# Keys copied into PSUM for the slot weights, and one shared chunk between the batches instead of two

**Profiler page.** How to read it: one execution, slowest core, us unless ns; L and a number is a source line. 1 busy time by engine, 2 the same in 40 slices (tenths; PEclk the granted TensorE clock), 3 DMA queues, 4 the chain that set the end, 5 groups by cost and what they waited for, 6 DMA issues and landing times.

```text
span 656.9 us, 13356 instructions
## 1 busy us (share of the span) xinstructions
PE 586.8 (89%) x3456; PEld 470.8 (72%) x3457; DVE 461.1 (70%) x1311; ACT 324.0 (49%) x633; POOL 446.6 (68%) x464
## 2 busy tenths in 40 slices
PE   2976988888889999999998999999999999999960
PEld 2655666665655999999995999999995656566630
DVE  3546688888756879766774567677475698769765
ACT  8474866665553545555542555555552144262422
POOL 1003777777777777777777777777764777777773
PEclk9988899998997999999999999999999999999995
DMA  8962666661113678877754688888866123121122
GB/s 242 352 134 52 138 157 148 145 145 52 50 53 92 179 231 238 231 228 216 230 157 140 185 232 228 244 232 232 228 196 210 52 53 99 53 82 52 52 64 64
DMA packets 124605, 101.32 MB, mean 154 GB/s; under 512 B 15334, under 2 KB 114494, under 8 KB 124094
## 3 DMA queue, kind: packets, MB, share of 16 engines
q1 hardware_dynamic: 63766, 48.41, 27.8%
q0 software_dynamic: 14336, 29.39, 15.4%
q10 hardware_dynamic: 46464, 23.07, 12.2%
HBM read 52.58 MB, written 48.23 MB: 153 GB/s over the span
## 4 chain that ended last, share of the span: by engine, by line
PE 67%; DVE 8%; issue 7%; POOL 6%; ACT 6%; DMA 5%; SPq 1%; POOLq 0%; DVEq 0%; ACTq 0%
PE GU L814 16%; PE OT L834 12%; PE XT L803 6%; POOL arena L512 6%; PE HT L823 6%; PE OT L616 4%; PE GU L595 3%; DMA arena<-os_dram,gslots 3%; PE GU L596 3%; PE GU L874 2%; PE GU L875 2%; PE XT L883 2%; ACT x1r L962 2%; PE GU L745 1%; PE OT L610 1%
## 5 line engine op out<-in xcount | busy, mean ns | idle before, releaser
L507 POOL DMA_INDIRECT xs_dram<-x1r,slots x224 | 226.4, 1011 | 123.5 <-issue 67.8
L512 POOL DMA_INDIRECT arena<-os_dram,gslots x224 | 218.2, 974 | 77.7 <-issue 65.6
L814 PE MATMUL GU<-wgu_sb,arena 128*128 x704 | 120.7, 314 | 0.1
L814 PEld LDWEIGHTS GU<-wgu_sb,arena 128*128 128x128 f32 x704 | 105.2, 190 | 1.4 <-issue 0.7
L834 PE MATMUL OT<-wd_sb,arena 88*128 x704 | 94.0, 276 | 1.7 <-ACT ol L1088 1.7
L1492 DVE TENSOR_TENSOR mlpw_sb<-GU,mlpw_sb 128x352 f32<-128x352 f32 x88 | 46.1, 524 | 66.9 <-ACT mlpw_sb L1078 60.2
L1088 ACT ACTIVATE ol<-OT 128x512 f32<-128x512 f32 x88 | 52.5, 597 | 81.8 <-PE OT L834 81.8
L834 PEld LDWEIGHTS OT<-wd_sb,arena 88*128 88x128 f32 x704 | 85.5, 192 | 3.1 <-issue 2.1
L1554 DVE SCALAR_TENSOR_TENSOR x_all<-arena,wk,x_all 128x128 f32<-128x128 f32 x224 | 66.4, 346 | 11.0 <-DMA arena<-os_dram,gslots 9.1
L1078 ACT ACTIVATE mlpw_sb<-GU 128x352 f32<-128x352 f32 x88 | 40.7, 463 | 48.4 <-PE GU L814 48.4
L1167 ACT ACTIVATE key<-GU 128x512 f32<-128x512 f32 x44 | 26.2, 597 | 71.1 <-PE GU L875 71.1
(11 more groups left out here) (206 smaller groups left out, 895.9 us busy)
## 6 DMA issues: line engine op xcount, KB each, us to landing
arena<-xs_dram SPq DMA_DIRECT2D x352, 64.0 KB
os_dram<-ol ACTq DMA_DIRECT2D x88, 256.0 KB
xs_dram<-ol SPq DMA_DIRECT2D x16, 512.0 KB
wgu_sb<-wgu_dram SPq DMA_DIRECT2D x1, 5632.0 KB
xs_dram<-x1r,slots POOLq DMA_INDIRECT x224
arena<-os_dram,gslots POOLq DMA_INDIRECT x224
wd_sb<-wd_dram SPq DMA_DIRECT2D x1, 2816.0 KB
x_all<-x_dram SPq DMA_DIRECT2D x8, 256.0 KB, 5.7
```

The lines of the kernel that those rows point to most:

```text
L507: g.indirect_dma_start(out=xs[b], out_offset=bass.IndirectOffsetOnAxis(ap=slots[:, t * K + k:t * K + k + 1], axis=0), in_=x1r[:, t, :], in ...
L512: return g.indirect_dma_start(out=gbuf[:, g_ % 2, t - SETS[g_][0], k, :], out_offset=None, in_=os[batch_of(t)], in_offset=bass.IndirectOff ...
L814: ins = mm(GU[:, 2 * r + i // 2, (i % 2) * 2 * I:(i % 2 + 1) * 2 * I], xg[:, r, i * P:(i + 1) * P], wgu_sb[:, bass.ds(at[i], 2 * I)], star ...
```

**Old kernel.**

| What | Value |
|---|---|
| time, median of 3 runs | 661.56 us (659.67 to 663.29) |
| profiled execution: time / span | 658.77 us / 656.9 us |
| PE busy | 586.8 us, 89% |
| DVE busy | 461.1 us, 70% |
| GpSimd (POOL) busy | 446.6 us, 68% |
| ACT busy | 324.0 us, 49% |
| chain that ended last | PE 67%, DVE 8%, issue 7%, POOL 6%, ACT 6%, DMA 5% |

**Task.**

```python
def _mlp(x, gw, uw, dw):
    return jax.nn.silu(x @ gw.T) * (x @ uw.T) @ dw.T
...
rw = _route(x, gate_w, gate_bias)          # 8 of 64 experts per token, weights sum to 2.5
expert_out = jax.vmap(lambda gw_, uw_, dw_: _mlp(x, gw_, uw_, dw_))(Wg, Wu, Wd)
routed = jnp.einsum('eth,te->th', expert_out, rw)
shared = _mlp(x, Sg, Su, Sd)
...
x = _layernorm(x + _L0_attn_ref(x, ...), axis=-1)
x = _layernorm(x + _L0_ffn_ref(x, ...), axis=-1)
```

**Modification.** ACT copies the keys of eight token tiles (128 x 512) into the PSUM bank `MI`, four times in all, and `slot_weights` reads them there. The first copy stands ahead of ACT's first quad. The loops of ACT and DVE over the quads in which slots are weighed are written out. One shared chunk runs between the batches and five behind batch 1.

```diff
-SH_A, SH_B = 2, 4
+KT = 8
+SH_A, SH_B = 2, 3
...
+        s_keyp = sem("s_keyp")
...
+        def keys_in_psum():
+
+            return MI[:, :].rearrange("p (t e) -> p t e", e=E)
...
-            def first_quads(b):
+            def copy_keys(j):
+
+                n = TFIRST[1]
+                act.wait_ge(s_gslot, 1 if KT * (j + 1) <= n else 2 if KT * (j + 1) <= n + TILES[1] // 2 else 3)
+                if j == 0:
+                    act.wait_ge(s_sc, NC)
+                else:
+                    act.wait_ge(s_wk, 3 * KT * j - 2)
+                hi = min(NST, (j + 1) * KT)
+                f(keys_in_psum()[:, 0:hi - j * KT, :], key[:, j * KT:hi, :], ACT.Copy).then_inc(s_keyp, 1)
+
+            def first_quads(b, weighed_to):
                 take_quad_x(Q0[b], 0)
                 take_quad_x(Q0[b] + 1, 1)
                 expert_silu(Q0[b], 0)
-                for u in range(UN):
-                    quad(b, Q0[b] + u, u)
-                with act.Fori(Q0[b] // UN + 1, Q0[b + 1] // UN - 1) as i:
+                for q in range(Q0[b], weighed_to):
+                    quad(b, q, q % UN)
+                    if q and q % (2 * KT) == 0:
+                        copy_keys(q // (2 * KT))
+                if weighed_to == Q0[b + 1] - UN:
+                    return
+                with act.Fori(weighed_to // UN, Q0[b + 1] // UN - 1) as i:
                     for u in range(UN):
                         quad(b, i * UN + u, u)
...
-            first_quads(0)
+            copy_keys(0)
+            first_quads(0, Q0[1] - UN)
             last_quads(0)
...
-            first_quads(1)
+            first_quads(1, 2 * NST)
...
-            def slot_weights(t, n):
-
-
-                one = bass.ds(t, 1)
-                v.tensor_tensor(wt3, bc(key[:, one, :], P, K, E),
-                                bc(keys[:, one, :].rearrange("p a k -> p k a"), P, K, E),
-                                ALU.is_equal).then_inc(s_wk, 1)
+            def slot_weights(t):
+
+
+                n = 3 * t
+                if t % KT == 0:
+                    dve.wait_ge(s_keyp, t // KT + 1)
+                v.tensor_tensor(wt3, bc(keys_in_psum()[:, t % KT, :].unsqueeze(1), P, K, E),
+                                bc(keys[:, t, :].unsqueeze(2), P, K, E), ALU.is_equal).then_inc(s_wk, 1)
...
             def weighed(b, lo, hi):
 
-                with dve.Fori(lo // UN, hi // UN) as i:
-                    for u in range(UN):
-                        quad(b, i * UN + u, u)
-                        if u % 2:
-                            slot_weights(i * WT + u // 2, i * (3 * WT) + 3 * (u // 2))
+                for q in range(lo, hi):
+                    quad(b, q, q)
+                    if q % 2:
+                        slot_weights(q // 2)
```

More of the change, by code:

```diff
@@ L1508, in _ @@
             wt3 = wtab[:, :].rearrange("p (k e) -> p k e", e=E)
-            def slot_weights(t, n):
-                one = bass.ds(t, 1)
-                v.tensor_tensor(wt3, bc(key[:, one, :], P, K, E),
-                                bc(keys[:, one, :].rearrange("p a k -> p k a"), P, K, E),
-                                ALU.is_equal).then_inc(s_wk, 1)
+            def slot_weights(t):
[4 more added lines that the diff above has]
+                                bc(keys[:, t, :].unsqueeze(2), P, K, E), ALU.is_equal).then_inc(s_wk, 1)
                 dve.wait_ge(s_wk, n + 1)
-                v.tensor_tensor(wt3, wt3, bc(rw[:, one, :], P, K, E), ALU.mult).then_inc(s_wk, 1)
+                v.tensor_tensor(wt3, wt3, bc(rw[:, t, :].unsqueeze(1), P, K, E), ALU.mult).then_inc(s_wk, 1)
                 dve.wait_ge(s_wk, n + 2)
-                v.tensor_reduce(wk[:, bass.ds(t * K, K)], wt3, AX_X, ALU.add).then_inc(s_wk, 1)
+                v.tensor_reduce(wk[:, t * K:(t + 1) * K], wt3, AX_X, ALU.add).then_inc(s_wk, 1)
                 dve.wait_ge(s_wk, n + 3)
@@ L1623, in _ @@
                 if q % 2:
-                    slot_weights(q // 2, 3 * (q // 2))
+                    slot_weights(q // 2)
                 if q == 2:
```

**Effect.** Slower: a run takes 0.59% more time than it did.

The changed kernel takes 665.79 us (664.02 to 667.37, 6 runs) against 661.42 us for the kernel before in runs beside it: ratio 1.0059, 95% interval 1.0039 to 1.0080. The medians differ by 4.4 us, and the ratio says 0.6% slower. The forecast was 661.4 us, with a range of 658.0 to 665.0 us.

A forecast was written before the change was run, and what follows sets the result against it. PE paces the expert quads and GpSimd's batch 1 gathers set the end, so batch 1's end counts. Batch 0 ending 3.4 us later against a 3.6 us gain sums to -0.2 us: 661.4 us, range 658.0 to 665.0.

The forecast's parts named there:

- The wait delays batch 0 by 3.4 us: Start of batch 0: ACT's first quad starts 4.7 us later behind the key copy; 0.5 and 0.8 us come back.
- One chunk less between the batches saves 3.6 us: Between the batches: with one shared chunk, batch 1's first transpose could start at 357.6 us instead of 361.24, 3.6 us gained.
- GpSimd's idle time of 5.17 us holds the later gathers of batch 0: Before batch 1's gathers at 504.63 us: GpSimd's 5.17 us of idle time absorbs batch 0's gathers starting 3.4 us later.
- The loads of batch 1 aren't what its first transpose waits for: Start of batch 1: faster scatters may start its loads earlier, but its first transpose does not wait for them; no gain counted.
- The later dense stage costs nothing: Behind batch 1: the moved chunk delays the dense stage some 3.5 us, but DVE waits 2.42 us there and GpSimd ends last.
- The other way out, 665.5 us: Whole kernel: batch 0's late start counts in full, PE's clock or longer instruction streams add; about 665.5 us; slower by over 0.5%: 0.20.

**Why the prediction missed.**

The main cause of the loss is the wait of the first key copy. The copy stands ahead of the first quad of batch 0 in ACT's program and waits for DVE's gather slots, so ACT, and PE behind it, stand still for over 5 us at the start of a stage that PE bounds for 130 us. The wait added alone to the kernel before gave 666.51 us against 662.03 (ratio 1.0088, 1.0062 to 1.0114). With the copy moved behind the first quad, all else of the change kept, the kernel took 660.28 us (0.9978, 0.9960 to 0.9995). The forecast had this wait and sized it too small. It missed because it set a gain of 3.6 us between the batches against it, of which the trace shows 0.55 us, and held that GpSimd's idle time would take up the late gathers of batch 0.

- **The wait delays batch 0 by 3.4 us: right mechanism, too small.** The forecast took 4.7 us for the late start, less 0.5 us for DVE's own slots and 0.8 us for a load that PE waited for. In the trace, from the end of the slots to DVE's first product it is 5.3 us more than before (217.48 us became 222.29 while the slots came 0.53 us earlier). PE had idled 5.42 us, and its first gate-up multiplication took 2.56 us instead of 1.46; that 1.1 us was named only as a risk. The loads did give back about 1 us: the delay of the gate-up multiplications was 5.60 us at the fifth quad (230.49 - 224.89) and 4.63 us at the eighth (239.39 - 234.76). Batch 0's last output multiplication began 4.08 us late.
- **One chunk less between the batches saves 3.6 us, so that batch 1 comes 0.2 us early: this failed.** The forecast added a down stage of 1.95 us and an addition of 0.7 us to the end of the first chunk's hidden product; its terms make 357.4 us, not the 357.6 us that it used, a difference that matters little. It priced them at the speed at which PE ran in the kernel before. In the changed kernel's trace PE ran at half clock from batch 0's last output multiplication on (granted clock 0.50 from 352.9 to 358.5 us), and the stretch from there to batch 1's first gate-up multiplication took 13.80 us instead of 14.35. With two chunks again and the wait in place it took 17.44 us, also at half clock: the chunk is worth 3.64 us there, and the clock takes 3.09 us back (17.44 - 14.35). Batch 1's last output multiplication thus began 3.20 us late (497.90 against 494.70 us). One chunk alone in the kernel before gave 661.88 us (ratio 1.0005, 0.9989 to 1.0021), with half clock in the same place, again at the start of batch 1, and 14.37 us for the stretch. So the sum lost most of the gain that it had set against the wait.
- **GpSimd's idle time of 5.17 us holds the later gathers of batch 0: this failed too.** The forecast set 5.17 us of idle time against a delay of 3.4 us. But the gathers of batch 0 began 5.26 us late (359.60 against 354.34 us): to the 4.08 us came 0.92 us by which the last output multiplication itself was longer at half clock. The last of them was at 507.48 us instead of 498.52, since GpSimd also waited 3.27 and 3.73 us among them, where it had waited 2.06 and 0.75 us before. Batch 1's first gather then came behind them, 4.10 us late, not behind its own stores, and the third waited 2.26 us more for a landing. The last gather was 5.68 us late, so in the trace some 2.5 us came on top of batch 1's own 3.20 us. With two chunks and the wait, batch 1 ended later (501.06 us) and GpSimd again stood idle, 6.15 us, ahead of its first gather. The dense stage's weights are loaded in the same stretch, from 489.88, 499.13 and 506.83 us; whether these loads slow the landings is not shown, as no run tried it.
- **The loads of batch 1 aren't what its first transpose waits for: it held in the changed kernel, where batch 0 was late and PE at half clock.** There they began at 353.24 us and the transpose at 364.73 us waited for DVE. With the copy moved, batch 0 ended 3.27 us earlier (349.63 us), the loads began at 355.07 us and PE waited 1.28 us for one.
- **The later dense stage costs nothing: held, though the stage came later than the 3.5 us of the forecast.** It began 8.3 us later (526.03 against 517.70 us), and GpSimd still came last; DVE still waited 0.90 us there for a gathered row, instead of 2.42 us.
- **The other way out, 665.5 us, by a late start that counts in full and a slower clock, came closest.** Slower by over 0.5% had a chance of 0.20. Both of its causes show in the trace, but the number is in part luck: it did not have GpSimd's queue.

In the changed kernel the granted clock was 0.82 of full speed in the 15 us from 217 us, behind PE's 5.42 us of idle time, against 1.00 before, and the eight multiplications ran 1.75 times as long (2.56 / 1.46). TensorE: Matmul & The Clock Gate of the Trainium skill, section Part 1: The HAM clock gate, lists 1.2 GHz for an idle TensorE and 2.4 GHz for a busy one. The trace agrees there.

What stays open: the kernel with the copy moved was 1.75 us faster than before (660.28 against 662.03 us). Whether the PSUM operand, the written-out loops or the chunk gave that wasn't separated. Nor is it shown how often PE falls to half clock between the batches. There is one trace for each kernel, and that of the kernel before, without a fall there, is of an execution 2.7 us faster than the median. Over whole executions the mean granted clock was 0.954 to 0.959 in the six runs of the changed kernel and 0.957 to 0.969 in 22 of the kernel before.

**What to carry to other kernels.**

Here a wait put at the head of ACT's stream for a batch was charged to everything behind it, 4.5 us of 662 when it was added alone. Before placing a copy, compare when its input is ready with when the next instruction on that engine could start, and put it one step further back if the consumer allows. Slack is to be counted along the engine that ends the kernel, with its work of the stage before still queued, not from the idle time ahead of one instruction. A local saving counts only up to the next release, here a load (1.28 us of waiting with the copy moved), and it has to be priced at the clock that the engine gets there: 3.64 us by rows at one clock were 0.55 us against the kernel before.

**What the runs showed of the hardware.**

- TensorE fell to half clock at the end of batch 0 in three of the six traces (the changed kernel, the same with two chunks, the kernel before with one) and not in the other three, with the same instructions ahead of it and idle gaps of 1.15 and 0.87 us. In the changed kernel the granted clock was 0.52 in the 6 us from 352 us, the last output multiplication took 2.07 us and a shared product 1.92 us; in the kernel before the clock was 1.00 there, and they took 1.15 and 1.02 us.
- In these traces a scatter of GpSimd takes longer when it begins within a DVE operation with two SBUF inputs. In the quads of batch 0 of the kernel before, the 11 scatters that begin within a comparison take 1.08 to 1.25 us; in the kernel after, where the comparison reads one input from PSUM, the 10 such scatters take 0.96 us. The multiplication by `rw`, which still reads two SBUF tiles, stretches scatters that begin within its first part, one of them to 1.33 us:

```profile
269.94 0.68 DVE L1538 TENSOR_TENSOR wtab<-MI,keys 128x512 f32<-128x512 f32 x1
270.27 0.96 POOL L513 DMA_INDIRECT xs_dram<-x1r,slots  x1 [0.30 <-issue]
...
276.40 0.69 DVE L1541 TENSOR_TENSOR wtab<-wtab,rw 128x512 f32<-128x512 f32 x1
276.60 1.33 POOL L513 DMA_INDIRECT xs_dram<-x1r,slots  x1 [0.30 <-issue]
```

  GPSIMD Engine Reference of the Trainium skill, section 1. Specifications, states that GpSimd's SBUF interfaces contend with DVE instructions that have two SBUF inputs. The 1.33 us agrees. The last scatter for batch 1 began at 349.82 us instead of 351.88, which brought no time in the changed kernel: the loads behind it came earlier, but PE's first transpose of batch 1 waited for DVE.
